# Turning the node features one graph earlier, into a second transposed buffer

**Profile.** One profiled execution on the slowest core, in us unless ns is written; L12 is line 12 of the kernel. 1 busy time (PEld: TensorE's weight loads), 2 busy tenths in 40 slices (PEclk: granted clock), 3 DMA queues, 4 the chain that ended last, 5 costly groups with the idle time before them and its releaser, 6 DMA issues. The chain is left out here.

```text
span 3869.8 us, 101279 instructions
## 1 busy us (share of the span) xinstructions
PE 3591.7 (93%) x27136; PEld 3210.7 (83%) x27136; DVE 2930.6 (76%) x10264; ACT 2454.0 (63%) x7832; POOL 1910.6 (49%) x2700
## 2 busy tenths in 40 slices
PE   7999999987999999997899999999996999999998
PEld 6888888876888888886789988888985888888887
DVE  5777777775767767777588888888885777777776
ACT  5777877876877877877233333233324888878786
POOL 2222222224666666665355555555553666666665
PEclk9999999998999999999899999999997999999999
DMA  5555555545454454453201111111103454545453
GB/s 146 125 130 134 130 124 140 132 106 138 116 126 114 117 123 115 117 126 98 70 29 33 33 33 33 33 33 33 33 22 82 111 133 108 135 110 133 113 129 89
DMA packets 193871, 375.44 MB, mean 97 GB/s; under 512 B 25520, under 2 KB 132272, under 8 KB 193712
## 3 DMA queue, kind: packets, MB, share of 16 engines
q1 hardware_dynamic: 193712, 373.79, 39.7%
HBM read 96.87 MB, written 50.33 MB: 38 GB/s over the span
## 5 line engine op out<-in xcount | busy, mean ns | idle before, releaser
L1185 DVE CUSTOM_DVE_ANT_0 L_shifted<-scores,L_edge 128x256 f32<-128x256 f32 x2304 | 876.7, 421 | 689.7 <-PE scores L762 564.7
L996 ACT ACTIVATE L_probs<-L_shifted,L_negmax 128x256 f32<-128x256 f32 x2304 | 1144.3, 501 | 103.4 <-DVE L_negmax L1185 95.7
L648 POOL TENSOR_TENSOR L_fold<-L_shifted 128x256 f32<-128x256 f32 x768 | 573.2, 746 | 564.0 <-DVE L_negmax L1185 525.1
L711 PE MATMUL proj<-L_xT,L_w_hi 128*128 128x256 f32 x3456 | 719.5, 305 | 111.4 <-DVE L_xT L1141 106.7
L711 PEld LDWEIGHTS proj<-L_xT,L_w_hi 128*128 128x128 f32 x3456 | 562.9, 201 | 178.6 <-DVE L_xT L1141 130.2
L785 PE MATMUL probsT<-ident,L_probs 128*128 128x128 f32 x4608 | 698.0, 274 | 5.5 <-ACT L_pT L1011 3.1
L711 PE MATMUL proj<-L_w_hi,L_xT 128*128 128x384 f32 x2304 | 657.4, 348 | 0.0
L679 POOL TENSOR_TENSOR L_hp<-L_hp,L_rows 128x384 f32<-128x384 f32 x384 | 416.8, 1091 | 458.6 <-ACT L_hp L1047 458.0
L1011 ACT ACTIVATE L_pT<-probsT 128x512 f32<-128x512 f32 x960 | 559.4, 583 | 4.2 <-PE probsT L785 3.9
L785 PEld LDWEIGHTS probsT<-ident,L_probs 128*128 128x128 f32 x4608 | 537.4, 141 | 8.1 <-issue 5.2
L762 PE MATMUL scores<-L_kq_stack 96*128 96x256 f32 x2304 | 512.3, 304 | 10.8 <-DMA L_kq_stack<-L_kq_parts 7.9
(11 more groups left out here) (108 smaller groups left out, 6404.6 us busy)
## 6 DMA issues: line engine op xcount, KB each, us to landing
L_kq_stack<-L_kq_parts SPq DMA_DIRECT2D x1152, 192.0 KB, 4.0
x_after<-y SPq DMA_DIRECT2D x96, 384.0 KB, 4.2
x_tiles<-x_after SPq DMA_DIRECT2D x96, 384.0 KB, 3.2
adj_tiles<-adj SPq DMA_DIRECT2D x128, 256.0 KB, 3.3
x_tiles<-x SPq DMA_DIRECT2D x32, 384.0 KB, 3.3
out<-y SPq DMA_DIRECT2D x32, 384.0 KB, 4.2
stage<-L_gnn_Wk SPq DMA_DIRECT2D x3, 576.0 KB, 7.9
stage<-L_gnn_Wq SPq DMA_DIRECT2D x3, 576.0 KB, 7.5
```

What stands on the lines that cost most here:

```text
L648: g_.tensor_tensor(L.fold[:], L.shifted[:, h % NSH, :, 0:N // 2], L.shifted[:, h % NSH, :, N // 2:N], ALU.add).then_inc(fold_half.h, 1)
L711: mm = t_.matmul(ps, lhsT(a, c), rhs(b, c), start=n == 0, stop=n == len(terms) - 1)
L996: ins = a_.activation(L.probs[:, s % NPB, q, :], L.shifted[:, s % NSH, q, :], ACT.Exp, scale=-1.0, bias=L.negmax[:, H * b + s, q:q + 1], a ...
L1185: ins = v_.tensor_tensor_reduce(L.shifted[:, h % NSH, q, :], sc_ps[h % 2][:, N * q:N * q + N], L.edge[:, QT * (n % GP) + q, :], 1.0, FMAX, ...
```

**Old kernel.**

- median of three runs: 3869.3 us (3868.15 to 3872.35)
- the profiled execution, its own time: 3871.51 us
- its span in the trace: 3869.8 us
- TensorE matmul busy, whole span: 3591.7 us, 93%
- VectorE / ScalarE / GpSimd busy: 2930.6 (76%) / 2454.0 (63%) / 1910.6 us (49%)
- 60 to 1000 us (mostly layer 0): TensorE / VectorE / ScalarE busy: 844.28 / 698.37 / 719.16 of 940 us
- 2100 to 2850 us (layer 2): TensorE busy: 750.00 of 750 us
- 2950 to 3800 us (layer 3): TensorE / VectorE / ScalarE busy: 810.88 / 614.69 / 680.37 of 850 us
- granted TensorE clock in those three stretches: 0.95, 1.00, 0.99

**Reference program.**

```python
q = (x @ Wq.T).reshape(B, N, NUM_HEADS, HEAD)
k = (x @ Wk.T).reshape(B, N, NUM_HEADS, HEAD)
v = (x @ Wv.T + bv).reshape(B, N, NUM_HEADS, HEAD)
a = jnp.einsum('bnhd,bmhd->bhnm', q, k) * SCALE + encoding_bias[:, None, :, :]
...
a = jax.nn.softmax(a, axis=-1)
o = jnp.einsum('bhnm,bmhd->bnhd', a, v).reshape(B, N, HIDDEN)
return o @ Wo.T + bo
...
x = _layernorm(x + _L0_gnn_ref(...)); x = _layernorm(x + _L1_gnn_ref(...))
x = _layernorm(x + _L2_gnn_ref(...)); x = _layernorm(x + _L3_gnn_ref(...))
```

**Modification.** A second transposed buffer is given to the attention layers too, and x is turned one graph further ahead: a half turns the graph two ahead (chunks 0 and 1 together in one bank at step 8, chunk 2 at step 10) while it projects the next graph from the other buffer. The keys go to steps 1 to 3, the queries to steps 4 to 6, the values to steps 7 and 10. The uses of the two banks fall from 11 to 10, and the evictions of turned chunks from three of 256 columns to one of 512 and one of 256 on each of ScalarE and VectorE. Three semaphores of their own (`x_full`, `x_hi`, `x_split`) follow the turned chunks; `same_bank` finds the use whose eviction frees a bank. The pipeline begins one half earlier, with transposes alone.

```diff
-PROJ_AT = {0: (0, 1), 1: (2,), 2: (3, 4), 3: (5,), 4: (6,), 5: (7,), 6: (8,), 8: (9,), 10: (10,)}
-PROJ_USES = 3 * KC + QT
-K_USE, Q_USE, V_USE = KC, 2 * KC, 3 * KC
+KEYS, QUERIES, TURNED, VALUES = range(4)
+USES = (*((KEYS, c) for c in range(KC)), *((QUERIES, c) for c in range(KC)),
+        (VALUES, 0), (TURNED, 0), (VALUES, 1), (TURNED, 1))
+USES_AT = {1: (0,), 2: (1,), 3: (2,), 4: (3,), 5: (4,), 6: (5,), 7: (6,), 8: (7,), 10: (8, 9)}
+TURNED_CHUNKS = ((0, 1), (2,))
+V_USE = 2 * KC
+PROJ_USES = V_USE + QT
+TURNS = len(TURNED_CHUNKS)
...
-        self.xT = sb(n + "xT", [P, 2, KC, N], F32R)
-        self.unit_xT = (self.xT, None if self.attn else sb(n + "xT_odd", [P, 2, KC, N], F32R))
+        self.xTs = (sb(n + "xT", [P, 2, KC, N], F32R), sb(n + "xT_odd", [P, 2, KC, N], F32R))
...
-    half(-1, 1, False, False, True)
-    half(0, 0, False, True, True)
-    half(0, 1, True, True, True)
+    half(-1, 0, False, False, False, True)
+    half(-1, 1, False, False, True, True)
+    half(0, 0, False, True, True, True)
+    half(0, 1, True, True, True, True)
...
+def same_bank(use, cur, nxt, later):
+
+    p = use - 2
+    while p >= -len(USES):
+        kind, k = USES[p % len(USES)]
+        here = p >= 0
+        if kind == TURNED:
+            if later if here else nxt:
+                return kind, k, 2 if here else 1
+        elif nxt if here else cur:
+            return kind, k, 1 if here else 0
+        p -= 2
+    return None
...
-                    if is_graph(i, b) and is_graph(i, b + GP):
+                def half(i, b, prev, cur, nxt, later):
+                    if cur and later:
 
                         wait_apart(sp, kept, kept.at(graph(i, b), 1))
                         wait_apart(sp, edge_ready, edge_ready.at(graph(i, b), 1))
-                        wait_apart(sp, proj_full, proj_full.at(graph(i, b), KC))
+                        wait_apart(sp, x_full, x_full.at(graph(i, b), TURNS))
                         load(i, b + GP)
...
-                def project(i, n, u):
-
-                    g, b = graph(i, n), n % GP
-                    ps = proj_ps[(PROJ_USES * b + u) % 2]
-
-                    free = proj_free if L.proj or u >= 2 else proj_act
-                    pe.wait_ge(free.h, free.at(g, u - 1))
-                    if u == 0:
-                        pe.wait_ge(x_loaded[b].h, x_loaded[b].at(of_parity(i, n), 16))
-                    if isinstance(i, int) and i < 0 and u in (K_USE, Q_USE, V_USE):
-
-                        pe.wait_ge(w_lo.h, w_lo.base + (len(L.mats) if u == V_USE else u // KC))
-                    if u < K_USE:
-                        mm = transpose_chunk(ps, L.x, b, u)
-                    elif u < V_USE:
-                        if u == K_USE:
-
-                            pe.wait_ge(proj_free.h, proj_free.at(g, KC))
-                        m, c = divmod(u - K_USE, KC)
-                        mm = parts3(ps[:, 0:N], lambda a, k: w_part(m)(a, k)[:, P * c:P * c + P],
-                                    lambda a, k: L.xT[:, a, k, :])
+                def project(i, b, use, cur, nxt, later):
+
+                    kind, k = USES[use]
+                    if not (later if kind == TURNED else nxt):
+                        return
+                    n = b + (2 if kind == TURNED else 1)
+                    g, xT = graph(i, n), L.xTs[n % GP]
+                    ps = proj_ps[use % 2]
+
+                    before = same_bank(use, cur, nxt, later)
+                    if before:
+                        kind_, k_, ahead_ = before
+                        g_ = graph(i, b + ahead_)
+                        if kind_ == TURNED:
+                            pe.wait_ge(x_split.h, x_split.at(g_, k_ + 1))
+                        elif kind_ == VALUES and not L.proj:
+                            pe.wait_ge(proj_act.h, proj_act.at(g_, k_ + 1))
+                        else:
+                            pe.wait_ge(proj_free.h, proj_free.at(g_, kind_ * KC + k_ + 1 if kind_ < TURNED
+                                                                 else V_USE + k_ + 1))
+                    if kind == TURNED:
+                        if k == 0:
+                            pe.wait_ge(x_loaded[n % GP].h, x_loaded[n % GP].at(of_parity(i, n), 16))
+                        for m, c in enumerate(TURNED_CHUNKS[k]):
+                            mm = transpose_chunk(ps[:, N * m:N * m + N], L.x, n % GP, c)
+                        mm.then_inc(x_full.h, 1)
+                        return
+                    if isinstance(i, int) and i < 0 and k == 0:
+
+                        pe.wait_ge(w_lo.h, w_lo.base + (len(L.mats) if kind == VALUES else kind + 1))
+                    if use == 0:
+
+                        pe.wait_ge(x_split.h, x_split.at(g, TURNS))
+                    if kind < TURNED:
+                        mm = parts3(ps[:, 0:N], lambda a, c: w_part(kind)(a, c)[:, P * k:P * k + P],
+                                    lambda a, c: xT[:, a, c, :])
                     else:
-                        q = u - V_USE
-                        mm = parts3(ps[:, 0:D], lambda a, k: L.xT[:, a, k, P * q:P * q + P], w_part(2))
+                        mm = parts3(ps[:, 0:D], lambda a, c: xT[:, a, c, P * k:P * k + P], w_part(2))
                     mm.then_inc(proj_full.h, 1)
...
-                        if nxt:
-                            for u in PROJ_AT.get(s, ()):
-                                project(i, b + 1, u)
+                        for use in USES_AT.get(s, ()):
+                            project(i, b, use, cur, nxt, later)
...
+                    if kind == TURNED:
+                        act.wait_ge(x_full.h, x_full.at(g, k + 1))
+                        if k == 0 and cur:
+
+                            act.wait_ge(proj_full.h, proj_full.at(graph(i, b), PROJ_USES))
+                        first, count = TURNED_CHUNKS[k][0], len(TURNED_CHUNKS[k])
+                        a_.activation(L.xTs[n % GP][:, 0, first:first + count, :].rearrange("p c n -> p (c n)"),
+                                      ps[:, 0:N * count], ACT.Copy).then_inc(x_hi.h, 1)
...
+                    if kind == TURNED:
+                        first, count = TURNED_CHUNKS[k][0], len(TURNED_CHUNKS[k])
+                        xT = L.xTs[n % GP]
+                        dve.wait_ge(x_hi.h, x_hi.at(g, k + 1))
+                        low(xT[:, 1, first:first + count, :].rearrange("p c n -> p (c n)"), ps[:, 0:N * count],
+                            xT[:, 0, first:first + count, :].rearrange("p c n -> p (c n)")).then_inc(x_split.h, 1)
```

More of the change, by code:

```diff
@@ L223, in halves @@
 def halves(eng, half):
-    half(-1, 1, False, False, True)
-    half(0, 0, False, True, True)
-    half(0, 1, True, True, True)
+    half(-1, 0, False, False, False, True)
+    half(-1, 1, False, False, True, True)
+    half(0, 0, False, True, True, True)
+    half(0, 1, True, True, True, True)
     with eng.Fori(1, PAIRS - 1) as i:
[L230 to L235, removed]
+        half(i, 0, True, True, True, True)
+        half(i, 1, True, True, True, True)
+    half(PAIRS - 1, 0, True, True, True, False)
+    half(PAIRS - 1, 1, True, True, False, False)
+    half(PAIRS, 0, True, False, False, False)
+    half(PAIRS, 1, False, False, False, False)
+def same_bank(use, cur, nxt, later):
[10 more added lines that the diff above has]
+    return None
 def units(eng, unit):
@@ L331, in build @@
         x_full = sem("x_full")
+        x_hi = sem("x_hi")
+        x_split = sem("x_split")
         proj_hi = sem("proj_hi")
@@ L384, in enter @@
                     s.per = 16 * 3
-                proj_full.per, proj_hi.per = PROJ_USES, 3 * KC
-                proj_free.per = PROJ_USES if L.proj else 3 * KC
+                x_full.per = x_hi.per = x_split.per = TURNS
+                proj_full.per, proj_hi.per = PROJ_USES, V_USE
+                proj_free.per = PROJ_USES if L.proj else V_USE
                 proj_act.per = 0 if L.proj else QT
@@ L506, in _ @@
                     load_matrix(k)
-                def half(i, b, prev, cur, nxt):
-                    if is_graph(i, b) and is_graph(i, b + GP):
+                def half(i, b, prev, cur, nxt, later):
+                    if cur and later:
                         wait_apart(sp, kept, kept.at(graph(i, b), 1))
                         wait_apart(sp, edge_ready, edge_ready.at(graph(i, b), 1))
-                        wait_apart(sp, proj_full, proj_full.at(graph(i, b), KC))
+                        wait_apart(sp, x_full, x_full.at(graph(i, b), TURNS))
                         load(i, b + GP)
@@ L638, in deviate, with half @@
                 g_.tensor_tensor(norm.rstd[:], norm.var[:], root[:], ALU.pow).then_inc(rstd_ready.h, 1 + more)
-            def half(L, i, b, prev, cur, nxt):
+            def half(L, i, b, prev, cur, nxt, later):
                 for s in range(H):
@@ L852, in half @@
                                    w_part(3)).then_inc(att_full.h, 1)
-                        if nxt:
```

(66 more changed lines are left out.)

**Forecast.** The prediction took TensorE to bound the attention layers: 3869 us before, minus 171 us of removed waits, plus about 35 us of new waits, gives 3733 us, with a range of 3685 to 3800 us.

**Outcome.** Run time went down by 3.7%.

The changed kernel takes 3723.1 us (median of four runs, 3722.65 to 3728.44) against 3868.73 us of the kernel before beside it: a ratio of 0.9628, with a 95% interval of 0.9611 to 0.9644. The profiled execution has a span of 3720.9 us, 148.9 us less than before.

A forecast was written before the change was run, and what follows sets the result against it.

The forecast's parts named there:

- the direction: Whole kernel: faster by over 0.2% chance 0.91, within 0.2% 0.04, slower by over 0.2% 0.05.
- The removed waits: Attention graphs' waits before first keys (106.7 us) and third transpose (76.3 us), less one of 12.1 us: 171 us off.
- New waits: Steps 8 and 9: TensorE sometimes runs into ScalarE and VectorE, busy with double-width and attention-output evictions; about 35 us added.
- Layer 2: Layer 2 is full already and gives nothing.
- TensorE as the bound: Attention layers, 60 to 1000 us: TensorE busy 844.28 of 940 us, VectorE and ScalarE about a quarter free.
- The earlier need of x: x read at step 8: its 3.2 us load open in 96 graphs would give 4005 us; four steps should cover it.

**Why the prediction was right, and where its sum was not.**

The main cause of the 146 us is that TensorE no longer stands still for transposed chunks of x: its waits for them fell from 183.0 to 32.1 us. With the second buffer the last chunk is finished about 4 us before the first key product reads it, in the half of layer 1 that was looked at, where it was finished 0.05 us before. The forecast of 3733 us against 3723.1 us measured, and the direction, rest on this.

- **The removed waits** were put at 171 us, with one wait of 12.1 us left over. Measured: 150.9 us. Three waits at layers' starts stayed, 28.2 us together. Before the change the same three were 12.1, 7.2 and 8.0 us, and the prediction set aside only the longest.
- **New waits** were put at 35 us, from double-width evictions that meet the attention output's at steps 8 and 9. This step failed in size and in place. They came to about 60 us: 34.1 us more for key and query banks, 17.9 us more in front of the attention output's transposes, 8.3 us in smaller ones. With the wide evictions split in two the kernel took 3708.23 us and kept the two larger waits (29.3 and 19.8 us), so the width of the evictions is not their cause. In layer 0 ScalarE may not write the first keys until the transfers that stack the previous graph's keys have read them; with the keys a step earlier it waited 79.5 us for these transfers between 100 and 800 us, against 13.4 us before, and TensorE waited behind it for a bank. With the keys alone put back to their old steps that wait was 37.5 us, TensorE's two larger waits were 9.7 and 1.5 us, and layer 0 took 803.6 instead of 826.9 us. So it is the earlier step of the keys that made them. In layer 1 the later keys cost 16 us; TensorE's waits for VectorE in front of scores rose there from 3.4 to 17.9 us.
- **Faster matmuls** were not in the sum at all. TensorE's busy time fell by 56.0 us at the same number of matmuls. In layer 0 the pauses had cost clock: with those in front of the keys filled with six useless transposes each, without a buffer or a step changed, the old kernel ran 26 us faster, with the granted clock from 100 to 800 us at 1.00 instead of 0.97. Its own matmuls were then busy 60.0 us less, so filling these pauses gives back as much as the whole 56.0 us: 33.2 us in layer 0, whose granted clock rose from 0.96 to 0.99, and 17.5 and 8.0 us in layers 1 and 3, where it rose by 0.01 at most. The time fell by less because the added transposes and the wait that was left (82.6 and 41.9 us) last longer than the 106.7 us of waiting before.
- **Layer 2** was to give nothing; it took 11 us more, 1107.4 instead of 1096.1 us. New there are 13 pauses of VectorE, 64.5 us in all, that nothing in the profile releases; the kernel with the evictions split has none and took 1096.4 us.
- **TensorE as the bound** of the attention layers holds for layer 3 and partly for layer 1 after the change: 0.65 us of TensorE work added to each graph in front of its keys, 21 us a layer, came back as 19.6 and 11.7 us. It does not hold for layer 0, which took the added work for 0.4 us.
- **The earlier need of x** as the way to a slower kernel did not come: transfers of x stood open only once, at a layer's start, for 7.5 us as before.

So the mechanism was right, but that the sum came within 10 us is luck: its misses nearly cancel. Net pauses gave 92.9 us and not 136, and the 56.0 us of faster matmuls, which the sum did not have, made up the rest. How these 56.0 us divide between the clock and the matmuls that are slower next to a pause at the same clock was not separated.

Distance had to be bought in the right place. In one buffer, with the keys a step later and in pairs, the kernel took 3893.21 us: the wait for a chunk became waits of 129.7 us for banks. With two buffers and all steps as of old it took 3785.55 us; the third chunk was then turned one step behind the first two and waited 0.69 us a graph for their bank in layers 1 and 3. With the keys alone at their old steps, and so without that wait, it took 3716.37 us. The first value moved along with the chunks, so the wait is the likely cause of the difference and not the only possible one. A step of its own for each key chunk is no cause of the gain.

**What to carry to other kernels.**

Where one engine is the bound and waits for a chain of two others at the same place in every round, preparing the operand a round earlier in a second buffer can take those waits away (here 150.9 of 183.0 us); look then for the next resource with one copy (here the parts that are being stacked), since work moved earlier will meet its readers. Do not price a pause of TensorE by its length alone: look at the granted clock and at the matmuls behind it (here 56.0 us). And moving only the reader later inside a full round moved the wait to the banks here.

**What the runs showed of the hardware that was not expected.**

**A short pause can cost clock for microseconds after it.** The kernel before, 304 to 310 us, in layer 0 (stretch, its length, busy us and instructions of PE, PEld, DVE, ACT and POOL, granted clock, DMA share, GB/s; the clock is the third number from the right):

```profile
304.00:305.00 1.00, 0.12 (x1) 0.12 (x2) 1.00 (x6) 0.93 (x3) 0.00 (x0) 1.00 1.27 224
305.00:306.00 1.00, 1.00 (x8) 1.00 (x9) 0.90 (x3) 0.00 (x0) 0.00 (x0) 0.78 0.68 217
306.00:307.00 1.00, 1.00 (x6) 1.00 (x6) 0.02 (x1) 0.13 (x1) 0.90 (x1) 0.50 0.51 191
307.00:308.00 1.00, 1.00 (x7) 1.00 (x6) 0.00 (x0) 0.35 (x1) 1.00 (x2) 0.50 0.01 5
308.00:309.00 1.00, 1.00 (x7) 1.00 (x7) 0.00 (x0) 0.42 (x2) 0.07 (x1) 0.51 0.00 0
309.00:310.00 1.00, 1.00 (x16) 0.65 (x18) 0.85 (x5) 1.00 (x5) 0.00 (x0) 1.00 0.39 41
```

TensorE paused 0.93 us in front of its third transpose up to 302.46 us and 1.29 us in front of its keys up to 304.88 us; from about 305.6 us its clock is half, 1.2 instead of 2.4 GHz, and pairs of key matmuls that took 0.40 us take 0.63 us, until 309 us. The Trainium skill's page "TensorE: Matmul & The Clock Gate", in its Part 1, says that the gate passes half of the pulses or all of them, by how busy the engine has been; this trace agrees, with 0.50 from 306 to 308 us and 1.00 before and after. Not every such pause costs clock: in layer 1, where the pause in front of the keys was 1.05 us in one half, the granted clock from 1000 to 1600 us was 0.99. Why the two layers differ was not tried.

**A transfer can hold back TensorE through ScalarE's queue.** In layer 0 of the changed kernel (timeline, start, us, engine, line):

```profile
413.50 0.47 ACT L1022 ACTIVATE L_kq_parts<-proj,L_kq_bias 128x256 fp32r<-128x256 f32 x1 [2.89 <-DMA L_kq_stack<-L_kq_parts]
...
414.01 0.48 DVE L1184 SCALAR_TENSOR_TENSOR L_kq_parts<-proj,L_kq_bias,L_kq_parts 128x256 fp32r<-128x256 f32 x1 [2.12 <-ACT L_kq_parts L1022]
...
414.55 0.50 PE L734 MATMUL proj<-L_xT,L_w_hi 128*128 128x256 f32 x2 [0.94 <-DVE L_kq_parts L1184]
```

ScalarE stood 2.89 us for the stacking transfers, VectorE 2.12 us for ScalarE, TensorE 0.94 us for VectorE. The Trainium skill's page "PSUM — Partial Sum Buffer", section "Engine vs sequencer instructions", calls the queues of ScalarE and VectorE strictly first in, first out; these rows agree, as no other work filled the two pauses.

**Layer 2 has two paces, and the slow one goes with pauses of VectorE.** Its source is the same in all eight kernels that ran, yet it took 1094.4 to 1096.4 us in four of them and 1105.5 to 1107.4 us in the other four, which are the four with merged evictions in the layers before. In each of these four VectorE stands 13 times in front of the same instruction, about 5 us each time and 63.8 to 64.5 us in all, and the profile shows nothing that it waited for ("issue"). The faster four have no such pause there. The queue for instructions (q14) moved 182 or 183 packets in the slower four and 117 in the faster. The wait and the queue in the changed kernel (for what, us in total, times, longest us; packets, MB, share of 16 engines), then the queue in the kernel before:

```profile
DVE L_c L1316 <- issue: 64.5, 13, 5.5
...
q14 instruction: 183, 1.49, 0.1%
```

```profile
q14 instruction: 117, 0.96, 0.1%
```

These rows suggest that VectorE waited for instructions to be fetched; that was not tried.

**A stretch that shows TensorE busy nearly throughout need not be full.** From 1000 to 1600 us, in layer 1 of the changed kernel, it is busy 598.33 of 600 us, and still 21 us of work added over this layer cost 11.7 us.
